# Two thunks of the second half's queue per turn of the closing loop, in place of one

**Profiler page.** One profiled execution on the slowest core, in us unless ns is written; L12 is line 12 of the kernel. 1 busy time (PEld: TensorE's weight loads), 2 busy tenths in 40 slices (PEclk: granted clock), 3 DMA queues, 4 the chain that ended last, 5 costly groups with the idle time before them and its releaser, 6 DMA issues.

```text
span 2041.0 us, 26097 instructions; the slowest of 8 cores (2001.2 to 2041.0 us)
## 1 busy us (share of the span) xinstructions
PE 1460.0 (72%) x7968; PEld 639.1 (31%) x7968; DVE 1154.8 (57%) x1524; ACT 1234.6 (60%) x687; POOL 245.5 (12%) x362
## 2 busy tenths in 40 slices
PE   1867657666676775677887887788878526599991
PEld 0333323333333232242332333333323102344440
DVE  0016757777675666575655566556666547444446
ACT  0228858788787968988779588687899900000000
POOL 1110101111111001020120210200101001022110
PEclk9889878898889988797999899999999768599995
DMA  9788687777776025072371551733311023144542
GB/s 158 96 117 133 88 180 117 123 119 116 123 119 99 1 42 78 1 119 42 58 108 23 84 93 37 113 53 59 51 22 26 1 88 104 20 77 69 83 62 82
DMA packets 146384, 162.47 MB, mean 80 GB/s; under 512 B 8784, under 2 KB 135888, under 8 KB 146128
## 3 DMA queue, kind: packets, MB, share of 16 engines
q0 software_dynamic: 137328, 128.10, 43.6%
q1 hardware_dynamic: 8928, 32.71, 4.6%
HBM read 269.65 MB, written 16.97 MB: 140 GB/s over the span
## 4 chain that ended last, share of the span: by engine, by line
PE 30%; ACT 28%; DMA 18%; DVE 11%; issue 10%; POOL 1%; DVEq 1%; ACTq 0%; SPq 0%; POOLq 0%
ACT spb L1064 14%; ACT t_exp L1064 13%; PE psK L1064 12%; PE psV L1064 11%; DMA xkb<-xkf 7%; DMA scr<-rsb 4%; PE psS L1064 4%; DVE pbb L1064 3%; DMA bcb<-scr 3%; DVE rsb L1064 2%; DMA xq<-xqf 2%; DVE stream L1064 2%; PE psA L1064 2%; DVE attn L1064 1%; PE psB L1064 1%
## 5 line engine op out<-in xcount | busy, mean ns | idle before, releaser
L1064 ACT ACTIVATE t_exp<-psS 128x2048 bf16<-128x2048 f32 x320 | 600.7, 1877 | 214.9 <-PE psS L1064 191.7
L1064 ACT ACTIVATE spb<-t_exp 128x2048 bf16<-128x2048 bf16 x320 | 611.2, 1910 | 86.0 <-DVE pbb L1064 44.6
L1064 DVE TENSOR_TENSOR pbb<-spb 128x2048 bf16<-128x2048 bf16 x320 | 390.1, 1219 | 267.6 <-ACT spb L1064 237.0
L1064 PE MATMUL psS<-qall,kb 64*128 64x512 bf16 x1280 | 210.7, 407 | 212.8 <-ACT t_exp L1064 187.3
L1064 PE MATMUL psA<-pbb,vb 128*65 128x512 bf16 x640 | 268.8, 420 | 79.5 <-DVE vb L1064 33.7
L1064 PE MATMUL psB<-pbb,vb 128*65 128x512 bf16 x640 | 264.6, 413 | 0.0
L1064 ACT ACTIVATE lnr<-lnv 128x4 f32<-128x4 f32 (+1 forms) x6 | 1.2, 206 | 366.6 <-DVE lnv L1064 366.6
L1064 DVE SCALAR_TENSOR_TENSOR stream<-psK,gates,stream 128x512 f32<-128x512 f32 x128 | 95.6, 747 | 130.8 <-PE psK L1064 130.6
L1064 DVE TENSOR_TENSOR pbb<-pbb,mkb 128x2048 bf16<-128x2048 bf16 x128 | 156.8, 1225 | 13.4 <-DVE pbb L1064 0.2
L1064 PEld LDWEIGHTS psA<-pbb,vb 128*65 128x65 bf16 x640 | 73.8, 115 | 274.9 <-issue 245.6
L1064 DVE SCALAR_TENSOR_TENSOR stream<-psV,gates,stream 128x512 f32<-128x512 f32 x128 | 96.0, 750 | 109.7 <-PE psV L1064 109.2
(11 more groups left out here) (90 smaller groups left out, 1396.8 us busy)
## 6 DMA issues: line engine op xcount, KB each, us to landing
xkb<-xkf POOLq DMA_DIRECT2D x64, 1024.0 KB, 11.9
qall<-ew POOLq DMA_DIRECT2D x64, 256.0 KB, 7.4
ewh<-ew POOLq DMA_DIRECT2D x64, 256.0 KB, 6.1
wqK<-wq POOLq DMA_DIRECT2D x16, 512.0 KB, 6.9
stream<-xot SPq DMA_DIRECT2D x16, 512.0 KB, 10.5
wqA<-wq POOLq DMA_DIRECT2D x8, 768.0 KB, 8.8
out<-stream SPq DMA_DIRECT2D x12, 512.0 KB, 2.6
kvs<-vb SPq DMA_DIRECT2D x8, 520.0 KB, 9.5
```

The source lines that it names most:

```text
L1064: instr = getattr(eng, method)(*args, **kw)
```

**Timings so far.**

| what | value |
|---|---|
| time, median of 2 runs (lowest, highest) | 2072.91 us (2049.01, 2096.82) |
| profiled execution: its own time | 2043.02 us |
| profiled execution: span of its slowest core, core 7 | 2041.0 us |
| spans of the 8 cores | 2001.2 to 2041.0 us |
| mean granted TensorE clock of core 7 | 0.891 |
| PE busy | 1460.0 us (72%) |
| DVE busy | 1154.8 us (57%) |
| ACT busy | 1234.6 us (60%) |
| last DVE work of attention in core 7's trace | 1657.1 us after the span's start |
| first expert matmul of half 1 | 1772.4 us |
| PE fully busy with the experts of half 1 | about 1778 to 1991 us |

**Reference program.**

```python
def attn(x, w_qkv, w_proj, b_proj):            # H = 16 heads of 64
    q, k, v = split_heads(einsum('btc,fc->btf', x, w_qkv))
    p = softplus(einsum('bhqd,bhkd->bhqk', q, k) * 64 ** -0.5)
    p = p * p * causal
    a = p / (sum(p, axis=-1, keepdims=True) + 1e-9)
    out = merge_heads(einsum('bhqk,bhkd->bhqd', a, v))
    return einsum('btc,oc->bto', out, w_proj) + b_proj
...
def ffn(x, router_w, expert_weights):          # 8 experts, the best 2 count
    probs = softmax(x @ router_w.T)
    vals, idx = top_k(probs, 2)
    w = vals / (vals.sum(-1) + 1e-6)
    combined = take(einsum('nh,eho->eno', x, expert_weights), idx)
    return ((combined + probs[idx]) * w).sum(axis=0)
...
x = layernorm(x + attn(x, ...))
x = layernorm(x + ffn(x, ...))
```

**Change tried.** The loop that empties the queues after attention takes one thunk of half 0 (`work_q`, and when that is empty `tail0`) and then thunks of half 1 (`q1`). It now takes up to two of half 1 per turn.

```diff
         while work_q or tail0 or q1:
             if work_q:
                 work_q.pop(0)[1]()
             elif tail0:
                 tail0.pop(0)[1]()
-            if q1:
-                q1.pop(0)[1]()
+            for _ in range(2):
+                if q1:
+                    q1.pop(0)[1]()
```

**After the run.** About level: a run takes 0.27% less time than it did.

With two thunks of half 1 per turn the kernel takes 2036.48 us (median of 43 runs), against 2041.13 us before (median of 42). The ratio is 0.9973, with a 95% interval of 0.9960 to 0.9986: 0.27% faster, or 5.5 us (2.9 to 8.2 us of 2041). The medians include executions in which one die was slower; the ratio leaves them out.

What follows compares the result with a forecast made beforehand. VectorE was taken to bound the window behind attention; 5 us of refilled idle time plus 2 us from moved applies made about 7 us less, 2046 to 2039 us, with a range of 2027 to 2076 us.

Steps and rivals of the forecast that it cites:

- The main cause: Behind attention VectorE bounds; spreading 15 turns over 30 thunks of half 1 gives it work between projections, 5 us back.
- The strongest rival, TensorE's clock: Projections of half 1: packed closer, they raise TensorE's clock, and that is the gain; posed with the experiments, no chance given.
- half to two thirds of 8.5 us of VectorE's idle time, 5 us: Behind attention: of VectorE's 6 us idle in a 40 us window and some 2.5 us after it, 5 us come back.
- about three old applies move into the transposes, another 2 us: Half 0's applies, 0.80 us each: about three move to where VectorE waits 1.55 us per tile, 2 us gained.
- the wait for the loaded rows stays: Before half 1's first residual add: the 9.36 us wait remains, since that add is still second in VectorE's order.
- The way to the slower side: Half 1's projections: TensorE stays at the lower clock, adds wait, 66 us against 59, about 2053 us; over 2% slower 0.03.

Runs made afterwards that it cites:

- TensorE kept at work: Old order of one thunk of half 1 per turn, plus unread extra matmuls on TensorE (32 ahead, 16 after each of three tiles): stretch 112.8 us, against 113.7 before.

**Why the prediction was right, and where its terms were off.**

The forecast was 7 us less, with no change beyond 2%. Measured were 5.5 us less (2.9 to 8.2) by the comparison of whole runs, and 3.9 us in the stretch that the change reorders. The direction and the place of the gain came as forecast. That the time fell inside a range of 49 us says little about a sum of 7 us, and of the 3.9 us 1.2 came from something that the sum did not hold.

**The main cause, as forecast.** Behind attention VectorE is the bound, and its work is the same in both orders; what is won is idle time of VectorE that is now filled. One thunk of the old half per thunk of the new used up the old work after 15 of the 24 projection and statistics thunks. The last tiles were then alone, and there VectorE (4.0 us of work per tile) keeps waiting for TensorE (5.2 us per tile at full clock): 1.39 and 1.15 us at the last two of eight tiles in the trace before. Two per turn stretches the same old work over all eight. VectorE's idle time in front of the residual adds, which are what reads TensorE's projections, fell from 3.5 to 1.8 us (means of eight cores), and the stretch from attention's end to the first expert matmul from 113.7 to 109.8 us. The load wait ahead of it (13.1 and 13.0 us) and the experts after it (223.6 us) are as they were. With two per turn beside the 7 thunks of statistics alone, and one per turn again beside the applies, that idle time was 0.8 us and the stretch 109.7 us: these 7 turns are the whole gain. With all old work put ahead, so that every tile of projections was alone, it rose to 9.8 us.

The 3.9 us, added up from the timelines of all cores: 1.7 us of filled waits in front of the adds; 1.0 us from two applies that left the projections (1.5 us of work) at the price of 0.5 us behind the batch; and 1.2 us from VectorE's own small delays, 0.7 us in front of multiplies with accumulate and 0.5 us in two tiny operations, which the last section tells and no run explains.

**The strongest rival, TensorE's clock,** does not carry the gain. In the same 40 us the granted clock rose from 0.79 to 0.91 on the slowest core, between its two levels of 1.2 and 2.4 GHz: fewer projections followed an idle time. The Trainium skill, "TensorE: Matmul & The Clock Gate", Part 1, has these two levels, with matmuls of 512 columns starting 426.7 ns apart at the lower and 215.7 ns at the upper. The trace agrees: 187 matmuls in 40 us of the experts are 214 ns each, and groups of eight took 3.57 or 1.89 us. But the clock matters only where VectorE waits behind a slow group, and it did so at least as much after as before. Before, there was one such wait, at the fourth tile: none on one core, 0.4 to 2.3 us on the other seven, 0.9 us in the mean. After, there was one of 1.4 us at the sixth tile on six of eight cores, 1.05 us in the mean, behind groups of 2.4 to 3.2 us, besides 0.2 to 0.7 us at the second tile on four cores. The cores without the larger wait took 112.7 us before (one core) and 108.8 us after (two cores): the same 4 us. And with the old order and extra matmuls that nobody read, so that every group from the fourth tile on took 1.89 us, the stretch still took 112.8 us, and the waits of 1.39 and 1.24 us at the last two tiles were still there.

**The step "half to two thirds of 8.5 us of VectorE's idle time, 5 us" was too large.** Idle time in the projections fell by 2.4 us, from 9.1 to 6.7. I had read all idle time of VectorE as something that other work can fill. Of the 9.1 us only 3.5 stood in front of residual adds, and 1.7 of those were filled. Another 3.5 us stood in front of the multiplies with accumulate, 0.17 to 0.73 us each, which follow a reduce of the same tile in the same thunk, so that no order of thunks puts other work between the two; it became 2.8 us. The profile puts 1.1 us of it before, and 0.4 us after, down to TensorE, but with TensorE kept at work a gap of the same 0.73 us was put down to VectorE on four cores. The rest, 2.1 us before and after, is smaller gaps.

**The step "about three old applies move into the transposes, another 2 us" failed.** Only two ended up behind the batch, and neither in the wait for the transposes. The first ran in the 0.71 us in which VectorE otherwise waits for ScalarE's reciprocal root; the second came between the two casts of a tile, behind the wait of 1.55 us for the transposes, and delayed the next apply. The rest of the stretch grew from 41.0 to 41.6 us. Against the order that leaves the applies in the projections, this took 1.5 us of work out of them, opened 1.0 us of new waits for TensorE (1.9 us against 1.0), and made the rest 0.5 us longer (41.6 us against 41.0): nothing in the sum, 109.8 against 109.7. The mechanism itself works where the place is right: with three per turn six applies ran directly behind an apply of half 1, the wait fell from 1.55 to 0.83 us, a tile kept its 3.81 us, and the whole stretch took 108.3 us.

**The step "the wait for the loaded rows stays" held.** In every interleaved order the first residual add is early in VectorE's order and holds all old work behind it, for 9.2 us on the slowest core after and 9.4 us before. Only the order with the old half first filled it, and it gave that back: 112.1 us.

**The way to the slower side,** TensorE at 8.3 us per tile for all eight tiles (the one slow tile before took 8.5 us, 1696.02 to 1704.56), did not come: on the slowest core only the first group of the first, second and fourth tile took about 3.5 us, all others 1.89 us.

**What stays open.** The comparison of whole runs has 5.5 us and the stretch 3.9; the interval (from 2.9 us) covers both, and no other stretch of the two traces differs in a way that can be told from the spread of attention's end, 1615 to 1658 us over the cores. Whether three per turn is faster than two in whole runs isn't settled either: its ratio to before is 0.9991 (0.9965 to 1.0018). Every figure for the stretch is from one profiled execution of eight cores per kernel. Differences of some tenths of a us between orders, as 109.8 and 109.7, are no more than that: the cores of one trace differ by 0.7 to 2.1 us, and the experts' stretch, which no order touches, had means from 222.8 to 223.6 us over the six kernels.

**What to carry to other kernels.**

When two queues of work are merged, what counts is that the filler lasts as long as the work that needs it: count the thunks of each, and look at whether the last ones of the needy queue run alone. Before idle time is counted as gain, split it by the instruction that it stands in front of, and not only by the name that the profile gives: here only the waits in front of instructions that read another engine's result could be filled, and gaps inside a thunk were out of reach of any order of thunks. And filler has a place, not only a rate: directly behind the instruction that another engine has to answer it is free, one instruction later it delays the chain.

**What the runs showed that I had not expected.**

The same eight applies cost the same whether they stand beside the last projections or two of them go behind the batch (109.7 and 109.8 us): taking two from the projections opened 1.0 us of waits for TensorE, and their new place cost 0.5 us.

VectorE's own small delays are not of one length. Of the five operations on 128x8 in the layernorm batch, the first and the last took 0.43 and 0.48 us before and 0.20 and 0.17 us after, the same instructions on the same shapes, and with two per turn beside the statistics alone the second took 0.36 us and the others 0.17 us. The gap between a reduce and its multiply with accumulate was 0.73 us once and 0.53 us once before, where after it was 0.38 us and 0.17 us as in the other tiles of its kind. All of this is alike on the eight cores. It goes with the order of the program: with TensorE kept at work and the old order, all four were as before. Together it is 1.2 us of the 3.9, which neither filled waits nor the clock explain. No run took it apart.
